# Pair scores of groups: whole-array transposes in every second quad, a return in five parts, a shorter last chain

## The chip, the cores and the metric

The kernel runs on one core of a Trainium2 chip. The metric is the device time of one execution in microseconds; a profile is one further execution with the hardware profiler on.

## The reference

For each of 512 groups of 48 persons, rows of 256 numbers are gathered, all 1128 pairs are multiplied element by element, and each pair gets a gate from a small network and a weighted sum. The gates are a softmax over the pairs.

```python
B, G, D, HID = (512, 48, 256, 30)
first = jnp.sum(first_embed[group][..., 0], axis=1)
v = person_embed[group]
iu, ju = np.triu_indices(G, k=1)
e = v[:, iu, :] * v[:, ju, :]
h = jax.nn.sigmoid(jnp.einsum('bpd,dh->bph', e, W1) + b1)
a = jax.nn.sigmoid(jnp.einsum('bph,ho->bpo', h, W2) + b2)[..., 0]
a_hat = jax.nn.softmax(a, axis=1)
second = jnp.einsum('bpd,bp,d->b', e, a_hat, p)
return jax.nn.sigmoid(first + second) * 2.0 - 1.0
```

Everything is float32.

## The kernel before, in words

The 512 groups are worked in 128 quads of four groups, two quads to an "oct" (three gathered tiles of 128 persons), four quads to a step, eight quads to a block. Each engine has its own instruction stream, written out by hand, and the streams meet only through semaphores; there is no planner.

For one quad, GpSimd gathers the persons' rows (line 322). TensorE transposes them into `members` in PSUM (line 539): every transpose is four matmuls against the identity, each on a tile of 32 columns of the array, and a quad has two chunks of the 256 features, each in a part of 128 persons and one of 64. ScalarE copies `members` to `ringed` (lines 703, 704). Pairs of the 42 "ring" members are products of `ringed` with itself shifted, made by VectorE in three instructions (lines 473, 476, 479) and by GpSimd in one (line 353). TensorE multiplies them by the 31 columns of `weights` (one for the sum with p, 30 for the hidden layer), each half of the pairs in `make_scores` (line 566). Pairs with the first six members don't need products: ScalarE has scaled the weights by those members a block ahead (line 713), and `make_member_scores` (line 578) multiplies `ringed` by them, in 48 short matmuls. ScalarE's tanh makes `hidden` (lines 753, 755). In every second quad `make_gates` (line 589) turns the hidden values of two quads into gates, and ScalarE's tanh reads them once a step (line 765).

TensorE's order for quad q is: ring scores of the first half, gates of the quad before (if any), transposes for quad q + 2, ring scores of the second half, member scores, in some quads a head transpose. Every float32 matmul shows as two records for its two passes, each with a weight load.

SyncE writes the sum rows of each quad and the gate rows of each step to HBM, and later brings them back with one group a partition, into space that the scaled weights no longer use: three quarters of them behind quad 120 (line 274), most of the rest behind quad 125 (line 288). The last 16 groups stay on the chip. ScalarE's `weigh` (line 718) takes the exponential of the gates with its sum, and VectorE multiplies and adds (line 502 for the four sets, line 524 for the last 16 groups), and a chain of small VectorE instructions (lines 513 to 529) makes the totals. The first-order term is a copy (line 497) and a predicated copy (line 498) of `firsts_table`, summed by TensorE (line 666).

SyncE's loop holds the fetches in its order:

```python
if quad == FETCH_EARLY:
    sp.wait_ge(s_hidden, quad + 1)
    fetch(quad, quad // STEP - 1, s_early, ...)
if quad == QUADS - STEP + 1:
    ...
```

Of the kernel before, what the change touches and what calls it, by code (L numbers as in the profile page):

```python
# [5 lines left out]
def group_scores_program(nc, r_group, table, p, w1, b1, w2, b2, sum_rows, gate_rows, out):  # L6

# [26 lines left out]
    P = 128  # L34
# [10 lines left out]
    ROWS = (RN - 1) // 2  # L45
# [6 lines left out]
    QUADS = B // QB  # L52
    CT = P // QB
    U = CH * QB
    SEGS = 3
# [44 lines left out]
    assert ROWS_FIRST < min(ROWS_DVE + ROWS_DVE_LAST) and max(ROWS_DVE) < ROWS and FETCH_EARLY < QUADS - STEP  # L100
# [20 lines left out]
    with ExitStack() as ctx:  # L121
        def sb(name, shape, dt=F32):
            return ctx.enter_context(nc.sbuf_tensor(name, shape, dt))
# [4 lines left out]
        def sem(name):  # L128
            return ctx.enter_context(nc.semaphore(name))
# [25 lines left out]
        firsts = sb("firsts", [P, TILE_ROWS])  # L155
# [62 lines left out]
        s_early, s_late = sem("s_early"), sem("s_late")  # L218
# [15 lines left out]
        def sums_out(quad):  # L234

            in_hbm = min(quad // 2 + 1, (QUADS - STEP) // 2)
            return 16 * (in_hbm + SEGS * (quad // 2 + 1 - in_hbm))

        with nc.Block() as block:
# [5 lines left out]
            def _(sp):  # L245
# [20 lines left out]
                whole = P * (FG - 1)  # L266

                def fetch(quads, steps, done, pieces):

                    for h in range(2):  # L270
                        sp.wait_ge(s_gateout[h], 16 * GATE_DMAS * ((steps + 1 - h) // 2))
                        sp.wait_ge(s_sumout[h], sums_out(quads - 2 + h))
                    for place, rows in pieces:
                        sp.dma_start(place, rows).then_inc(done, 16)

                for quad in range(QUADS - 1):
                    here = hidden[0:P:CT, quad % 2, :]
                    if quad == FETCH_EARLY:
                        sp.wait_ge(s_hidden, quad + 1)
                        fetch(quad, quad // STEP - 1, s_early,  # L280
                              [(dst[:, 0:FG - 1, :], rows[0:whole, :].rearrange("(g p) w -> p g w", p=P))
                               for dst, rows in ((all_gates, gate_rows), (all_sums, sum_rows))])
                    if quad == QUADS - STEP + 1:
                        for h in range(2):
                            sp.wait_ge(s_gateout[h], 16 * GATE_DMAS * ((STEPS - h) // 2))
                            sp.wait_ge(s_sumout[h], 16 * (QUADS - STEP) // 2 + (16 * SEGS if h == 0 else 0))
                        for dst, rows in ((all_gates, gate_rows), (all_sums, sum_rows)):
                            sp.dma_start(dst[0:LATE, FG - 1, :], rows[whole:whole + LATE, :]).then_inc(s_late, 16)
                    sp.wait_ge(s_hidden, quad + 1)
# [26 lines left out]
            def _(pool):  # L316
# [73 lines left out]
                nc.gpsimd.memset(oct_of[:, :], 1.0)  # L390
# [20 lines left out]
            def _(dve):  # L411
# [85 lines left out]
                link(nc.vector.tensor_copy(firsts[:, :], firsts_table[:, :, 0]))  # L497
                nc.vector.copy_predicated(firsts[:, :], from_end[:, :], firsts_table[:, :, 1]).then_inc(s_firsts, 1)
# [17 lines left out]
                link(nc.vector.tensor_scalar(stat[:, FIRST, :], stat[:, FIRST, :], SMALL, None, ALU.mult))  # L516
# [16 lines left out]
            def _(pe):  # L533
# [8 lines left out]
                def transpose_quad(quad):  # L542
                    o = quad // 2
                    slot = o % 2
                    if quad % 2 == 0:
                        pe.wait_ge(s_gath_even[slot], 16 * (GT - 1) * (o // 2 + 1))
                        parts = ((0, 0, P, 0), (1, 0, HALF_TILE, P))
                    else:
                        pe.wait_ge(s_gath_odd[slot], 16 * (o // 2 + 1))
                        parts = ((2, 0, P, HALF_TILE), (1, HALF_TILE, P, 0))  # L550
                    for c in range(CH):
                        for j, p0, p1, col in parts:
                            at = c * QB * G + col
                            last = transpose(members[:, quad % 2, at:at + p1 - p0], gathered[:, slot, j, c * P:(c + 1) * P],
                                             p0, p1)
                    last.then_inc(s_members, 1)
# [71 lines left out]
                for quad in range(QUADS):  # L628
# [17 lines left out]
                    if quad + 2 < QUADS:  # L646
                        transpose_quad(quad + 2)
# [17 lines left out]
                for j in range(GT):  # L665
                    last = nc.tensor.matmul(members[:, 1, 0:2 * STEPS], group_of[:, j, :], firsts[:, j:TILE_ROWS:GT],
                                            start=(j == 0), stop=(j == GT - 1))
# [14 lines left out]
            def _(act):  # L682
# [47 lines left out]
                for quad in range(QUADS):  # L730
# [6 lines left out]
                    if quad == QUADS - 1:  # L737
# [77 lines left out]
```

## Time and profile before

| what | value |
|---|---|
| median of 3 runs | 775.35 us (772.23 to 776.44) |
| profiled execution | 772.51 us, span 770.8 us |
| mean granted TensorE clock | 0.994 of full |
| busy share of the span | VectorE 95%, TensorE 92%, GpSimd 90%, ScalarE 88% |
| TensorE matmul records | 22520, and as many weight loads |
| DMA | 40.86 MB, mean 53 GB/s |

The profiled execution lies 2.8 us below the median. Matmuls overlap one another in the array, so TensorE's busy time counts more than its pace; the time from the start of one group of matmuls to the start of the next says what it costs. "issue" as the end of an idle time means that the engine waited for nothing that the profile shows.

### The profile page before, as it was taken

To read this page: it belongs to the slowest core of one execution; us is meant where nothing else is said; L and a number is where in the kernel's file an instruction comes from. 1 tells how busy PE (TensorE), PEld (TensorE's weight loads), DVE (VectorE), ACT (ScalarE), POOL (GpSimd) and SP (SyncE) were. 2 spreads that over 40 slices of the span, in tenths; PEclk is the share of its full clock that TensorE was granted. 3 is DMA by queue.
4 is the path that set the end of the run, shared out by engine and by line. 5 is a ranking of instruction groups with operands and counts; after the bars stand their busy time and mean duration, and the time that the engine had idled before them with its cause. 6 is when DMAs were issued, how large, how long until landed. Compare 5 with 4: busy or idle time off the path is not lost.

```text
span 770.8 us, 48863 instructions
## 1 busy us (share of the span) xinstructions
PE 711.5 (92%) x22520; PEld 472.6 (61%) x22520; DVE 735.4 (95%) x441; ACT 677.9 (88%) x1675; POOL 696.9 (90%) x362
## 2 busy tenths in 40 slices
PE   3798999999999999999989999999999999999895
PEld 2454666666666666666656656666666666655563
DVE  6989999999999999999999999999999999999896
ACT  3999989999998998999889889999998999999453
POOL 7997998999999999999999999999999999999884
PEclk9999999999999999999999999999999999999999
DMA  4222222222232222222222222222223222122702
GB/s 55 48 50 37 53 50 46 52 51 44 52 58 41 54 50 41 55 49 49 48 45 52 50 52 49 49 51 47 47 48 55 47 47 52 40 53 46 228 19 58
DMA packets 21892, 40.86 MB, mean 53 GB/s; under 512 B 10068, under 2 KB 13288, under 8 KB 21688
## 3 DMA queue, kind: packets, MB, share of 16 engines
q0 software_dynamic: 10368, 28.55, 21.5%
q1 hardware_dynamic: 9872, 9.19, 4.0%
q8 instruction: 177, 2.90, 1.5%
q10 hardware_dynamic: 1448, 0.01, 0.1%
q14 instruction: 27, 0.22, 0.1%
HBM read 33.17 MB, written 4.48 MB: 49 GB/s over the span
## 4 chain that ended last, share of the span: by engine, by line
PE 76%; ACT 10%; issue 7%; POOL 5%; DMA 1%; DVE 0%; another core or an unknown queue 0%; POOLq 0%; DVEq 0%
PE score L566 40%; PE by_member L578 18%; PE members L539 9%; ACT scaled L713 7%; PE gates_of L589 7%; POOL pairs L353 3%; PE by_member L539 2%; POOL gathered L322 2%; ACT hidden L753 1%; ACT hidden L755 1%; DMA heads_rows<-in_table_dram,heads_idx 1%; ACT ringed L703 0%; DMA raw_soon<-in_r_group_dram 0%; POOL heads_rows L336 0%; ACT ringed L704 0%
## 5 line engine op out<-in xcount | busy, mean ns | idle before, releaser
L473 DVE TENSOR_TENSOR pairs<-members,ringed 128x3696 f32<-128x3696 f32 x128 | 512.2, 4002 | 22.4 <-ACT ringed L704 12.8
L353 POOL TENSOR_TENSOR pairs<-ringed 128x1680 f32<-128x1680 f32 (+1 forms) x128 | 477.5, 3730 | 14.2 <-ACT ringed L704 6.4
L566 PE MATMUL score<-pairs,weights 128*32 128x431 f32 x4096 | 440.8, 529 | 7.6 <-issue 5.5
L713 ACT ACTIVATE scaled<-heads,weights 128x192 f32<-128x192 f32 (+1 forms) x992 | 422.2, 635 | 0.0
L578 PEld LDWEIGHTS by_member<-ringed,scaled 128*32 128x32 f32 x12288 | 173.1, 110 | 83.1 <-issue 64.5
L566 PEld LDWEIGHTS score<-pairs,weights 128*32 128x32 f32 x4096 | 144.1, 110 | 116.8 <-issue 107.6
L322 POOL DMA_INDIRECT gathered<-in_table_dram,person_idx x186 | 180.6, 971 | 38.4 <-issue 34.7
L578 PE MATMUL by_member<-ringed,scaled 128*32 128x46 f32 (+4 forms) x12288 | 181.7, 205 | 21.3 <-issue 16.4
L479 DVE TENSOR_TENSOR pairs<-members,ringed 128x1344 f32<-128x1344 f32 (+1 forms) x128 | 191.3, 1495 | 0.0
L753 ACT ACTIVATE hidden<-score,bias 128x862 f32<-128x862 f32 x127 | 127.1, 1001 | 18.3 <-PE score L566 17.9
L539 PEld LDWEIGHTS members<-ident,gathered 128*32 128x32 f32 x4096 | 115.1, 111 | 37.4 <-issue 22.2
L539 PE MATMUL members<-ident,gathered 128*32 128x128 f32 (+1 forms) x4096 | 121.3, 249 | 7.9 <-DMA gathered<-in_table_dram,soon_idx 3.8
L755 ACT ACTIVATE hidden<-by_member,bias 128x267 f32<-128x267 f32 x127 | 62.4, 491 | 35.9 <-PE by_member L539 17.8
L589 PE MATMUL gates_of<-hidden,gate_w 128*32 128x188 f32 x1488 | 76.7, 325 | 7.3 <-ACT heads L759 4.1
L703 ACT COPY ringed<-members 128x384 f32<-128x384 f32 x128 | 67.9, 530 | 14.8 <-PE members L539 14.7
L589 PEld LDWEIGHTS gates_of<-hidden,gate_w 128*32 128x32 f32 x1488 | 55.1, 110 | 41.2 <-ACT heads L759 15.2
L476 DVE TENSOR_TENSOR pairs<-members,ringed 128x168 f32<-128x168 f32 x128 | 41.2, 322 | 0.0
L704 ACT COPY ringed<-members 128x160 f32<-128x160 f32 x128 | 39.0, 305 | 0.0
L539 PE MATMUL by_member<-ident,heads_rows 128*32 128x64 f32 (+1 forms) x512 | 26.2, 261 | 2.4 <-DMA heads_rows<-in_table_dram,heads_idx 1.7
L336 POOL DMA_INDIRECT heads_rows<-in_table_dram,heads_idx x16 | 15.7, 979 | 4.9 <-issue 4.9
L698 ACT COPY firsts_table<-gathered 128x6 f32<-128x6 f32 x64 | 15.2, 237 | 4.4 <-PE members L539 4.4
L765 ACT ACTIVATE gates<-gates_of,bias 128x376 f32<-128x376 f32 x31 | 18.0, 580 | 0.0
(88 smaller groups left out, 92.5 us busy)
## 6 DMA issues: line engine op xcount, KB each, us to landing
gathered<-in_table_dram,person_idx POOLq DMA_INDIRECT x186, 3.6
sum_rows<-hidden SPq DMA_DIRECT2D x124, 17.6 KB
gate_rows<-gates SPq DMA_DIRECT2D x124, 11.8 KB
gate_rows<-gates SPq DMA_DIRECT2D x124, 5.9 KB
scaled<-gate_rows SPq DMA_DIRECT2D x1, 1692.0 KB, 9.7
scaled<-sum_rows SPq DMA_DIRECT2D x1, 1692.0 KB, 13.9
scaled<-gate_rows SPq DMA_DIRECT2D x1, 493.5 KB, 4.0
scaled<-sum_rows SPq DMA_DIRECT2D x1, 493.5 KB, 5.0
```

The lines of the kernel that those rows point to most:

```text
L322: nc.gpsimd.indirect_dma_start(gathered[:, o % 2, j, :], None, table[:, :], bass.IndirectOffsetOnAxis(ap=idx, axis=0)).then_inc(done[o % 2 ...
L353: nc.gpsimd.tensor_tensor(rows_of(quad, k0, ROWS + 1 - k0), repeated(ringed[:, quad % STEP, :, XH:G], ROWS + 1 - k0), ring_from(quad, k0, ...
L473: nc.vector.tensor_tensor(rows_of(quad, 1, ROWS_FIRST), repeated(here[:, :, XH:G], ROWS_FIRST), ring_from(quad, 1, ROWS_FIRST), ALU.mult). ...
L479: nc.vector.tensor_tensor(rows_of(quad, k0, nk), repeated(here[:, :, XH:G], nk), ring_from(quad, k0, nk), ALU.mult).then_inc(s_edve, 1)
L539: last = nc.tensor.matmul(to[x:x + CT, :], rows[:, x:x + CT], ident[:, p0:p1], start=True, stop=True)
L566: last = nc.tensor.matmul(score[CT * t:CT * (t + 1), quad % 2, s, 0:BANK], weights[:, c, :], pairs[:, quad % 2, c, t, s * BANK:(s + 1) * B ...
L578: last = nc.tensor.matmul(by_member[CT * t:CT * (t + 1), col:col + G - 1 - a], scaled_w[:, block % 2, c, a * BG + QB * at + t, :], ringed[ ...
L589: nc.tensor.matmul(gates_of[CT * j:CT * (j + 1), at:at + SIXTH], gate_w[:, s, :], hidden[:, odd, k * SIXTH:(k + 1) * SIXTH], start=(s == 0 ...
L703: nc.scalar.copy(ringed[:, quad % STEP, :, 0:G], here)
L713: last = nc.scalar.activation(to, by, ACT.Copy, scale=weights[:, c, h:h + 1])
L753: nc.scalar.activation(by_ring, score[:, slot, :, 0:BANK], ACT.Tanh, bias=bias1[:, :]).then_inc(s_read, 1)
L755: last = nc.scalar.activation(here[:, 0:MEMBER], by_member[:, 0:MEMBER], ACT.Tanh, bias=bias1[:, :])
```

## The change

Three things change. In quads 0, 2, ... 124 of TensorE's loop, which are those with gates, the transposes for quad q + 2 no longer go through four column tiles: each part is one transpose on the whole array (`nc.tensor.transpose`, 4 instructions a quad in place of 16), the parts of 64 persons with 64 rows. Second, the sums and gates come back in five parts, each with a wait for the rows it needs: 128 groups behind each of quads 120, 121 and 122, 96 groups behind quad 123 and 16 behind quad 125, with a semaphore for each of the first three. Third, in the last stretch, the copy of line 497 and the multiplication of line 516 go (the mask `oct_of` carries the factor), and ScalarE weighs the fourth set ahead of the last tanh, not behind it.

```diff
-                def fetch(quads, steps, done, pieces):
+                def fetch(steps, g, r0, r1, done):
                     for h in range(2):
                         sp.wait_ge(s_gateout[h], 16 * GATE_DMAS * ((steps + 1 - h) // 2))
-                        sp.wait_ge(s_sumout[h], sums_out(quads - 2 + h))
-                    for place, rows in pieces:
-                        sp.dma_start(place, rows).then_inc(done, 16)
+                        sp.wait_ge(s_sumout[h], sums_out(STEP * steps - 2 + h))
+                    for place, rows in ((all_gates, gate_rows), (all_sums, sum_rows)):
+                        sp.dma_start(place[r0:r1, g, :], rows[P * g + r0:P * g + r1, :]).then_inc(done, 16)
...
-                    if quad == FETCH_EARLY:
-                        sp.wait_ge(s_hidden, quad + 1)
-                        fetch(quad, quad // STEP - 1, s_early,
-                              [(dst[:, 0:FG - 1, :], rows[0:whole, :].rearrange("(g p) w -> p g w", p=P))
-                               for dst, rows in ((all_gates, gate_rows), (all_sums, sum_rows))])
+                    sp.wait_ge(s_hidden, quad + 1)
+                    if FETCH_EARLY <= quad < FETCH_EARLY + FG - 1:
+                        fetch(FETCH_EARLY // STEP - 1, quad - FETCH_EARLY, 0, P, s_early[quad - FETCH_EARLY])
+                    if quad == FETCH_EARLY + FG - 1:
+                        fetch(FETCH_EARLY // STEP, FG - 1, 0, LATE - STEP_B, s_late)
                     if quad == QUADS - STEP + 1:
...
+                        fetch(STEPS - 1, FG - 1, LATE - STEP_B, LATE, s_late)
-                    sp.wait_ge(s_hidden, quad + 1)
...
-                nc.gpsimd.memset(oct_of[:, :], 1.0)
+                nc.gpsimd.memset(oct_of[:, :], SMALL)
...
-                link(nc.vector.tensor_copy(firsts[:, :], firsts_table[:, :, 0]))
-                nc.vector.copy_predicated(firsts[:, :], from_end[:, :], firsts_table[:, :, 1]).then_inc(s_firsts, 1)
+                nc.vector.copy_predicated(firsts_table[:, :, 0], from_end[:, :], firsts_table[:, :, 1]).then_inc(s_firsts, 1)
...
-                link(nc.vector.tensor_scalar(stat[:, FIRST, :], stat[:, FIRST, :], SMALL, None, ALU.mult))
...
+                def transpose_whole(to, rows, p0, p1):
+                    return nc.tensor.transpose(to, rows[p0:p1, :], ident[p0:p1, p0:p1])
+
-                def transpose_quad(quad):
+                def transpose_quad(quad, how=transpose):
...
-                        transpose_quad(quad + 2)
+                        transpose_quad(quad + 2, transpose_whole if quad % 2 == 0 else transpose)
...
+                        act.wait_ge(s_late, 64)
+                        weigh(all_gates[0:LATE, FG - 1, :], stat[0:LATE, DEN, FG - 1:FG])
                         act.wait_ge(s_last_score, 3)
                         nc.scalar.activation(by_ring[:, 1, :], score[:, slot, 1, 0:BANK], ACT.Tanh,
                                              bias=bias1[:, :]).then_inc(s_last_hidden, 1)
-                        act.wait_ge(s_late, 32)
-                        weigh(all_gates[0:LATE, FG - 1, :], stat[0:LATE, DEN, FG - 1:FG])
...
-                        act.wait_ge(s_early, 32)
+                        act.wait_ge(s_early[g], 32)
```

## Rows read from the trace of the kernel before

**Rows 1.** Busy time of each engine in two stretches (us from the span's start).

```profile
core 0: us, PE busy (x) PEld busy (x) DVE busy (x) ACT busy (x) POOL busy (x), PEclk, DMA share, GB/s
11.70:80.00 68.30, 56.40 (x1688) 34.33 (x1692) 62.42 (x36) 64.62 (x182) 60.06 (x31) 0.98 0.26 47
80.00:711.00 631.00, 605.79 (x19450) 406.80 (x19440) 619.33 (x333) 584.72 (x1438) 587.53 (x295) 1.00 0.26 49
```

**Rows 2.** Timeline of TensorE in 300 to 325 us: start, length, group.

```profile
312.14 1.17 PE L589 MATMUL gates_of<-hidden,gate_w 128*32 128x188 f32 x24
313.10 0.87 PE L539 MATMUL members<-ident,gathered 128*32 128x128 f32 x32
313.76 1.66 PE L566 MATMUL score<-pairs,weights 128*32 128x431 f32 x16
315.21 1.16 PE L578 MATMUL by_member<-ringed,scaled 128*32 128x47 f32 x96
316.20 1.66 PE L566 MATMUL score<-pairs,weights 128*32 128x431 f32 x16
```

**Rows 3.** Waits in 80 to 711 us: sum, times, longest.

```profile
PE by_member L578 <- issue: 12.0, 27, 1.2
...
DVE pairs L473 <- ACT ringed L704: 7.0, 16, 0.8
...
DVE pairs L473 <- PE score L566: 4.4, 8, 0.8
```

**Rows 4.** The page's DMA queues and DMA issues (last figure: us to landing).

```profile
q8 instruction: 177, 2.90, 1.5%
...
scaled<-sum_rows SPq DMA_DIRECT2D x1, 1692.0 KB, 13.9
...
scaled<-sum_rows SPq DMA_DIRECT2D x1, 493.5 KB, 5.0
```

**Rows 5.** Timeline in 716 to 735 us: the first large halt.

```profile
727.36 2.37 PE L566 MATMUL score<-pairs,weights 128*32 128x431 f32 x10 [3.78 <-issue]
...
733.53 4.01 DVE L473 TENSOR_TENSOR pairs<-members,ringed 128x3696 f32<-128x3696 f32 x1 [4.31 <-PE score L566]
```

**Rows 6.** DMA queues in the stretch 725 to 727 us.

```profile
q8 instruction: 1, 0.02, 3.0%
```

**Rows 7.** The chain that ends last, 754 to 771 us.

```profile
756.48 2.83 issue
```

**Rows 8.** Timelines of TensorE: whole-array transposes, tiled ones, line 666.

```profile
7.10 0.55 PE L614 MATMUL members<-ident,rows_of_persons 96*128 96x96 f32 x2 [7.10 <-DVE rows_of_persons L424]
7.45 0.53 PE L614 MATMUL members<-ident,rows_neg 96*128 96x96 f32 x2
9.47 1.51 PE L539 MATMUL members<-ident,gathered 128*32 128x128 f32 x32 [1.50 <-DMA gathered<-in_table_dram,soon_idx]
...
760.34 1.75 PE L566 MATMUL score<-pairs,weights 128*32 128x431 f32 x15
762.02 0.90 PE L666 MATMUL members<-firsts,group_of 128*128 128x64 f32 x6
...
762.02 0.74 PEld L666 LDWEIGHTS members<-firsts,group_of 128*128 128x128 f32 x6 [0.70 <-issue]
```

**Rows 9.** VectorE's waits in 11.7 to 80 us.

```profile
DVE pairs L473 <- ACT ringed L704: 6.4, 9, 1.3
```

**Rows 10.** Timeline of the tail, 755 to 771 us.

```profile
760.54 3.30 SPq L309 DMA_DIRECT2D last_sums<-scaled  x3
762.15 0.62 ACT L745 ACTIVATE scaled<-score,bias 128x431 f32<-128x431 f32 x1 [1.64 <-PE score L566]
762.67 1.13 ACT L718 ACTIVATE scaled<-scaled 112x1128 f32<-112x1128 f32 x1
764.04 1.33 DVE L502 CUSTOM_DVE_ANT_0 scaled<-scaled 112x1128 f32<-112x1128 f32 x1 [3.55 <-ACT scaled L718]
766.79 0.55 DVE L524 CUSTOM_DVE_ANT_0 last_sums<-last_sums,last_gates 96x376 f32<-96x376 f32 x1
```

More of the change, by code:

```diff
@@ L99, in group_scores_program @@
     assert GATE_ROWS <= GATE_STRIDE and REST * PACK == P and BLOCKS % PACK == 0 and P == QB * BG and 2 * FG * PAIRS + MEMBER + 2 * BANK <= CH * HEAD_ROWS * CT
-    assert ROWS_FIRST < min(ROWS_DVE + ROWS_DVE_LAST) and max(ROWS_DVE) < ROWS and FETCH_EARLY < QUADS - STEP
+    assert ROWS_FIRST < min(ROWS_DVE + ROWS_DVE_LAST) and max(ROWS_DVE) < ROWS and FETCH_EARLY + FG == QUADS - STEP and FETCH_EARLY % STEP == 0
     def rows_dve(quad):
@@ L154, in group_scores_program @@
         firsts_table = sb("firsts_table", [P, TILE_ROWS, 2])
-        firsts = sb("firsts", [P, TILE_ROWS])
         group_of = sb("group_of", [P, GT, P])
@@ L217, in group_scores_program @@
         s_stat, s_last_stat, s_ratio = sem("s_stat"), sem("s_last_stat"), sem("s_ratio")
-        s_early, s_late = sem("s_early"), sem("s_late")
+        s_early, s_late = [sem(f"s_early{g}") for g in range(FG - 1)], sem("s_late")
         s_last_sums = sem("s_last_sums")
@@ L264, in _ @@
                 load_heads(2, BLOCKS, s_raw_later)
-                whole = P * (FG - 1)
-                def fetch(quads, steps, done, pieces):
+                def fetch(steps, g, r0, r1, done):
                     for h in range(2):
                         sp.wait_ge(s_gateout[h], 16 * GATE_DMAS * ((steps + 1 - h) // 2))
-                        sp.wait_ge(s_sumout[h], sums_out(quads - 2 + h))
-                    for place, rows in pieces:
-                        sp.dma_start(place, rows).then_inc(done, 16)
+                        sp.wait_ge(s_sumout[h], sums_out(STEP * steps - 2 + h))
+                    for place, rows in ((all_gates, gate_rows), (all_sums, sum_rows)):
+                        sp.dma_start(place[r0:r1, g, :], rows[P * g + r0:P * g + r1, :]).then_inc(done, 16)
                 for quad in range(QUADS - 1):
                     here = hidden[0:P:CT, quad % 2, :]
-                    if quad == FETCH_EARLY:
-                        sp.wait_ge(s_hidden, quad + 1)
-                        fetch(quad, quad // STEP - 1, s_early,
-                              [(dst[:, 0:FG - 1, :], rows[0:whole, :].rearrange("(g p) w -> p g w", p=P))
-                               for dst, rows in ((all_gates, gate_rows), (all_sums, sum_rows))])
-                    if quad == QUADS - STEP + 1:
[L284 to L288, printed above, removed]
-                    sp.wait_ge(s_hidden, quad + 1)
+                    sp.wait_ge(s_hidden, quad + 1)
[3 more added lines that the diff above has]
+                        fetch(FETCH_EARLY // STEP, FG - 1, 0, LATE - STEP_B, s_late)
+                    if quad == QUADS - STEP + 1:
+                        fetch(STEPS - 1, FG - 1, LATE - STEP_B, LATE, s_late)
                     if quad < QUADS - STEP:
@@ L553, in transpose_quad @@
                             at = c * QB * G + col
-                            last = transpose(members[:, quad % 2, at:at + p1 - p0], gathered[:, slot, j, c * P:(c + 1) * P],
+                            last = how(members[:, quad % 2, at:at + p1 - p0], gathered[:, slot, j, c * P:(c + 1) * P],
                                              p0, p1)
@@ L665, in _ @@
                 for j in range(GT):
-                    last = nc.tensor.matmul(members[:, 1, 0:2 * STEPS], group_of[:, j, :], firsts[:, j:TILE_ROWS:GT],
+                    last = nc.tensor.matmul(members[:, 1, 0:2 * STEPS], group_of[:, j, :], firsts_table[:, j:TILE_ROWS:GT, 0],
                                             start=(j == 0), stop=(j == GT - 1))
```

## The prediction, made before the changed kernel was run

> **What bounds the kernel now.** I read the busy time by stretch first, then the waits, then the timelines of one pair of quads, of the two big halts and of the tail. Between 80 and 711 us VectorE is busy 619.3 of 631 us in 333 instructions, three a quad: 5.58 us a quad, with 11.7 us idle in all [rows 1]. TensorE shows 605.8 us busy, but a busy matmul overlaps the next one, so I count from start to start instead. In the pair of quads at 312 us, which ran without a halt, the gates take 0.96 us (312.14 to 313.10), the transposes 0.66, the ring scores of one half 1.45 and the member scores 0.99 [rows 2]. A pair of quads is four halves of ring scores, two member scores, two transposes and one set of gates: 4 x 1.45 + 2 x 0.99 + 2 x 0.66 + 0.96 = 10.1 us, plus some 0.2 for head transposes, against 2 x 5.65 = 11.3 us between starts (631 us over 56 pairs). So VectorE bounds the steady part, and TensorE has about 1 us in 11 to lose.
>
> What VectorE does lose there, it loses to TensorE's lateness: 7.0 us for the ringed copies (which follow the transposes) and 4.4 us for the scores [rows 3]. TensorE's own halts include 12.0 us in 27 halts in the member scores that nothing but "issue" ended [rows 3]. The reader is to see what those are: all instruction packets are 177 with 2.90 MB [rows 4], and TensorE has 2 x 22520 = 45040 instructions, so they carry 64 bytes each, 256 to a packet of 16 KB. Where 192 short instructions come in 0.99 us, one packet lasts briefly, and the next may not be there.
>
> Two halts are large. The fetch of 2 x 1692 KB that SyncE issues behind quad 120 lands up to 13.9 us later [rows 4]. TensorE halts 3.78 us until 727.36 with no semaphore behind it, an instruction packet comes only in the stretch 725 to 727, and VectorE then stands 4.31 us [rows 5, 6]. The second fetch (two of 493.5 KB, 5.0 us to land) is followed by the same at 756.48: 2.83 us of "issue" on the chain that ends last [rows 4, 7].
>
> **The change, part by part.** The profiled execution took 772.5 us with a span of 770.8 (1.7 around it), 2.8 below the median of 775.35. I sum on the span and take the differences to the median.
>
> *Transposes.* Of quads 0 to 124 every second one (63) swaps 16 matmuls for 4. The old ones show 32 records a quad, two passes each, 0.66 us [rows 2]. The existing whole-array transposes at line 614 show two records for two instructions, so one pass. Two of them, 96 columns each, take 0.35 us from start to start (7.10 to 7.45), 0.17 each, in a stretch where the 32 old records still took 1.51 us [rows 8] against 0.87 later [rows 2], so at about half pace: 0.09 us warm, 0.12 for 128 columns, 0.06 for 64. The whole-array weight load costs (0.74 - 0.19) / 5 = 0.11 by line 666 (six loads; 0.19 is the length of one) [rows 8], and is the floor for the narrow ones: 2 x 0.12 + 2 x 0.11 = 0.46 us. If the 0.17 were full pace already, it would be 2 x 0.23 + 2 x 0.12 = 0.70. Changing from tiles of 32 columns to the whole array costs extra. At line 666 the first whole-array matmul begins at 762.02; the ring scores ahead of it end at 760.34 + 1.75 = 762.09, and in the steady part the following group starts 0.21 before such an end (313.76 + 1.66 against 315.21) [rows 2, 8]. So 0.14 us for the way in, up to 0.25 if the 0.11 of its load is exposed too; the way back is in no row, I take the same (bounds 0 and 0.25). Both ways: 0.46 + 0.28 = 0.74 us against 0.66: +0.1 us a quad, +6 us of TensorE's time in all (bounds -0.2 and +0.5 a quad).
> Against that stand the instructions: 64 become 8, 56 x 63 = 3528 fewer, 7.8% of 45040, and they go where gates, transposes and member scores lie close together. I take half of the 12 to 19 us of halts at "issue": 9 us of TensorE's time (bounds 2 and 15; only the member scores' row is shown). Net TensorE gains some 3 us, all in the quads that are its longer ones (gates). VectorE's 11.7 us idle is the cap; I book **-2.0 us** (bounds +8 and -9). The first 80 us stay: there VectorE waits 6.4 us for ringed copies while ScalarE is busy 64.6 of 68.3 us [rows 1, 9].
>
> The Trainium skill bears on both. "TensorEngine Tiling (Array Packing)", Key Properties, says that changing the tiling mode, not merely the tile, drains the engine; row 762.02 agrees that a change costs something. By that rule the 64-row halves would be modes of their own, which is the rival below. "Runtime: NRT & Kernel Launch", Instruction fetch mechanics, says that blocks hold 16 KiB and that crossing one is mostly hidden; the size agrees with 2.90 MB over 177, the hiding does not with 12.0 us in 27 halts. If it were right, the fewer instructions would be worth nothing and this term would be +2 or so in place of -2, near rival 2.
>
> *Five fetches.* 3.4 MB at once becomes 1.15 MB behind each of quads 120, 121 and 122 and 0.87 behind 123; 0.14 MB comes behind 125. SyncE's waits ahead of each are for rows sent out two quads or more before, so its queue (the sum rows, behind which ScalarE's second tanh waits) is not held. Weighing starts at quad 124, two quads after the third part. One instruction packet can then wait behind 1.15 MB, not 3.4: by the 0.99 MB case it comes some 2.8 us late [rows 7]. TensorE may lag VectorE by about 3 us before VectorE notices (ring scores of one half wait for VectorE and have a quad, less 0.66 and 1.45), and ScalarE is idle half of the time here, so a lag is made good. I book 3.3 of the 4.3 us (bounds 1.0 and 4.4): **-3.3 us**. A fetch as wide per row as before moves the same bytes; nothing else is late.
>
> *Tail.* Only 0.14 MB is fetched behind quad 125. The halt of 2.83 us at 756.5 [rows 7] loses its cause; I leave 0.5 of it. The weighing of the last group moves ahead of the last tanh, into the 1.64 us in which ScalarE waits for the scores [rows 10]; it needs 1.13 + 0.19. So VectorE's last large product no longer starts at 764.04 but when the three others are done. One link goes (about 0.2 us: 765.37 to 766.79 holds seven), and the copy of 0.85 at the start lies where VectorE stands 3.55 us later: nothing by itself, though it keeps the four products early. What is last then is the last row sums: their DMA issues end at 763.84, 1.07 after the last tanh, and I take 1 to 2 us for landing, so 2.2 us behind that tanh; the gates' tanh and exponential also end 2.2 us behind it (762.77 to 765.0). Line 524 would start at 762.77 - 2.83 + 0.5 + 2.3 = 762.8 in place of 766.79: -4.0; I book **-3.9 us** (bounds -1.7, when the halt stays, and -4.4). What follows line 524 is unchanged [rows 10].
>
> Sum: -2.0 - 3.3 - 3.9 = -9.2 us: span 761.6, median 775.35 - 9.2 = **766.1 us**.
>
> **Rivals.**
> 1. Every shape change drains (whole array to 64 rows and back also). The order is 128, 64, 128, 64 rows: five changes, 5 x 0.14 + 0.46 - 0.66 = +0.5 us a quad, 30 us less 9 of relief. TensorE's slack of 1 us a pair minus halts (0.35) takes nearly all; some +6 reach VectorE: 775.35 - 7.2 + 6 = 774. It decides, and the kernel is slower, from about 0.25 us a change: +1.0 us a changed quad, 65 us less 37 of slack and 9 of relief = +19: **787 us**. For it: the 0.14 of the one change seen. Against: the 64-row load is shown nowhere, and nothing in line 614 or 666 costs that much. Chance 0.08 for slower, 0.10 for 774.
> 2. The main loop doesn't move (halts fall elsewhere): 775.35 - 7.2 = **768.2**. Chance 0.12.
> 3. The halts at "issue" are what makes VectorE wait, and go: -9 in place of -2: **759**. Chance 0.10.
> 4. The split doesn't do what it says: four parts in a row keep the DMA so full that each instruction packet comes late, and 756.5 halts anyway: -2.0 - 0 - 1.7: **771.6**. Chance 0.07.
> My forecast has the other 0.53, with a range of 762 to 771.
>
> **How the numbers follow.** A measurement of this kernel tells about 0.5% (3.9 us) from no change, so faster means below 771.5, slower above 779.2. Faster: 0.51 of 0.53, 0.11 of 0.12, 0.10, 0.03 of 0.07, 0.03 of 0.10: 0.78. Slower: 0.08. Same: 0.14. The range of 8 in 10 goes from 760 (most of rival 3 outside) to 774 (rival 1 mostly outside).
>
> **What would show it.** Right: no VectorE wait above 1.5 us around quad 124; no TensorE "issue" above 1 us after 750; line 502's fourth product right behind its third; line 524 within 2.6 us of the end of line 745 (4.0 now: 762.77 to 766.79); 8 records a changed quad and its transposes, start to start, 0.6 to 0.9 us; fewer instruction packets by 13 or 14 (3528 / 256). Wrong: transposes above 1.1 us, ringed waits on VectorE above 15 us in 80 to 711 us, or instruction halts of 2 us between 711 and 733 at several quads.

## The result and the profile after

The change made the kernel slower: 782.46 us median (779.31 to 785.06, 9 runs) against 774.49 (772.23 to 783.75, 9 runs) on the same chip, a ratio of 1.0085 with a 95% interval of 1.006 to 1.0111. The profiled execution took 782.9 us with a span of 781.1, that of before 772.5 with 770.8. So the profiles lie 10.3 us apart in span and the medians 8.0: the profile of before is of one of its shortest executions. In all ratios below, executions of a slower state, in which some of the kernel before fell, are left out.

I cut the span of each profile at the starts of VectorE's large products (the 128x3696 one of each quad), so that the same work stands in each piece. In microseconds:

| kernel | to quad 10 | quad 10 to 120 | quad 120 to the last ring product's end | tail | span |
|---|---|---|---|---|---|
| before | 77.9 | 628.8 | 48.0 | 16.1 | 770.8 |
| after | 78.9 | 641.4 | 46.4 | 14.3 | 781.1 |
| predicted difference | 0 | -2.0 | -3.3 | -3.9 | -9.2 |
| measured difference | +1.0 | +12.6 | -1.6 | -1.8 | +10.3 |

The loss lies in the main loop. The +1.0 ahead of it is not shown to be the transposes': VectorE's first large product starts at 12.55 us where it started at 11.75, before any transpose that the change touches, and it does so at 12.57 in tiled_all, which has none of them. The busy time by stretch of the kernel after, which answers to [rows 1] (columns as there):

```profile
11.70:80.00 68.30, 56.72 (x1536) 34.02 (x1536) 61.66 (x38) 64.60 (x180) 59.05 (x31) 0.98 0.27 46
80.00:711.00 631.00, 618.37 (x17497) 379.68 (x17493) 609.36 (x325) 573.66 (x1406) 577.54 (x290) 1.00 0.27 48
```

VectorE (third figure) is busy 609.36 us where it was 619.33, in as long a stretch: it got through 325 products, not 333. TensorE shows 12.6 us more with 1953 fewer records. The timeline of TensorE and VectorE, 319 to 325 us of the kernel after, shows a quad with gates (against [rows 2]):

```profile
320.68 1.17 PE L584 MATMUL gates_of<-hidden,gate_w 128*32 128x188 f32 x24
321.78 0.99 PE L535 MATMUL members<-ident,gathered 128*128 128x128 f32 x4
...
322.70 1.65 PE L561 MATMUL score<-pairs,weights 128*32 128x431 f32 x16
...
324.49 4.01 DVE L467 TENSOR_TENSOR pairs<-members,ringed 128x3696 f32<-128x3696 f32 x1 [0.82 <-PE score L561]
```

From the start of the gates to the start of the transposes it takes 1.10 us (0.96 before: the way in, 0.14). From the start of the four transposes to the next scores it takes 0.92 us, where 32 records took 0.66. The scores that start at 322.70 end at 324.35, and VectorE, which had been ready for 0.82 us, starts right then. The whole is 0.40 us more in a quad with gates, 63 times: 25 us of TensorE's time. In the quad ahead of this one TensorE had also stood 1.03 us with nothing behind it that the profile shows (same kernel, TensorE's timeline from 308 us):

```profile
316.09 0.25 PE L531 MATMUL members<-ident,gathered 128*32 128x64 f32 x3 [1.03 <-issue]
```

The waits of the kernel after in 80 to 711 us (sum, times, longest), for [rows 3]:

```profile
DVE pairs L467 <- PE score L561: 14.5, 27, 1.4
...
DVE pairs L467 <- ACT ringed L699: 6.7, 17, 0.6
...
PE by_member L573 <- issue: 5.3, 23, 0.4
```

The halts at "issue" fell from 12.0 to 5.3 us, as forecast; the waits of VectorE for scores rose from 4.4 to 14.5, in 27 places that were 8. They are not spread over all quads with gates: 24 of the 27 stand ahead of VectorE's products 12, 16, 20 and so on, every fourth one, behind TensorE's quads 10, 14, 18 and so on; behind the other quads with gates there are 3. The step to such a fourth product takes 6.17 us on average where it took 5.87 before, all the other steps 5.72 where they took 5.66. The page's DMA queues and issues of the kernel after, for [rows 4]:

```profile
q8 instruction: 163, 2.67, 1.4%
...
scaled<-gate_rows SPq DMA_DIRECT2D x3, 564.0 KB, 3.8
scaled<-sum_rows SPq DMA_DIRECT2D x3, 564.0 KB, 5.5
```

14 instruction packets fewer, and a part of the fetch lands in 5.5 us, where the one large fetch took 13.9. But a halt is still there, at quad 126 in place of 124 (timeline of the kernel after, 744 to 757 us, for [rows 5, 7]; SPq is SyncE's queue, and the L273 row is the second half of the third part):

```profile
744.43 0.43 SPq L273 DMA_DIRECT2D scaled<-sum_rows  x1
...
745.67 0.75 PE L531 MATMUL members<-ident,gathered 128*32 128x128 f32 x24 [0.51 <-issue]
...
751.06 0.35 PE L573 MATMUL by_member<-ringed,scaled 128*32 128x42 f32 x14 [2.28 <-issue]
...
756.49 4.01 DVE L467 TENSOR_TENSOR pairs<-members,ringed 128x3696 f32<-128x3696 f32 x1 [2.69 <-PE score L561]
```

One instruction packet arrives in 748 to 750 us, as this halt runs (DMA queues of that stretch, for [rows 6]):

```profile
q8 instruction: 1, 0.02, 2.9%
```

In the tail a new wait stands, for the masks that GpSimd builds for the sums of the firsts. The timeline of the kernel after, 767 to 777 us, for [rows 10]:

```profile
767.28 1.88 POOL L388 TENSOR_SCALAR_AFFINE_SELECT group_of<-group_of 128x384 f32<-128x384 f32 x1
...
769.13 1.21 POOL L390 TENSOR_SCALAR_AFFINE_SELECT oct_of<-oct_of 128x16 f32<-128x16 f32 x1
...
770.40 1.96 POOL L393 TENSOR_SCALAR_AFFINE_SELECT group_of<-group_of 128x384 f32<-128x384 f32 x1
...
772.10 0.62 ACT L742 ACTIVATE scaled<-score,bias 128x431 f32<-128x431 f32 x1 [0.27 <-PE score L561]
772.33 1.21 POOL L395 TENSOR_SCALAR_AFFINE_SELECT oct_of<-oct_of 128x16 f32<-128x16 f32 x1
...
773.69 0.91 PE L661 MATMUL members<-firsts_table,group_of 128*128 128x64 f32 x6 [1.65 <-POOL oct_of L395]
...
774.53 0.83 PE L591 MATMUL gates_of<-scaled,gate_w 128*32 128x376 f32 x6
```

The same four steps of GpSimd in the timeline of the kernel before:

```profile
754.50 0.86 POOL L394 TENSOR_SCALAR_AFFINE_SELECT group_of<-group_of 128x384 f32<-128x384 f32 x1
...
755.32 0.20 POOL L396 TENSOR_SCALAR_AFFINE_SELECT oct_of<-oct_of 128x16 f32<-128x16 f32 x1
...
755.59 1.00 POOL L399 TENSOR_SCALAR_AFFINE_SELECT group_of<-group_of 128x384 f32<-128x384 f32 x1
...
756.55 1.21 POOL L401 TENSOR_SCALAR_AFFINE_SELECT oct_of<-oct_of 128x16 f32<-128x16 f32 x1
```

They took 3.3 us then (754.50 to 757.76) and take 6.3 now (767.28 to 773.54), beside other work of VectorE (its copies before, its weighted products now, which start earlier since the copy of 0.85 us is gone). TensorE stands 1.65 us for them, and the last gates are queued behind those sums.

### The profile page after: what moved, and what is told of

Its sections match the earlier page's. It is cut to its first block, busy times and chain, and to the rows that moved or that the text cites. A ratio compares the mean times of both kernels' runs of the same rounds, so it can differ in the third digit from the quotient of the medians.

```text
span 781.1 us, 45345 instructions
## 1 busy us (share of the span) xinstructions
PE 738.2 (95%) x20756; PEld 452.9 (58%) x20756; DVE 736.8 (94%) x439; ACT 680.2 (87%) x1675; POOL 698.0 (89%) x362
## 4 chain that ended last, share of the span: by engine, by line
PE 88%; ACT 5%; issue 3%; POOL 2%; DMA 1%; DVE 0%; DVEq 0%; POOLq 0%
PE score L561 46%; PE by_member L573 20%; PE gates_of L584 8%; PE members L535 7%; PE members L531 5%; ACT scaled L708 4%; PE by_member L531 2%; DMA gathered<-in_table_dram,soon_idx 1%; POOL pairs L347 1%; ACT hidden L748 1%; ACT hidden L750 0%; DMA raw_soon<-in_r_group_dram 0%; ACT ringed L698 0%; POOL gathered L316 0%; POOL group_of L393 0%
## 5 line engine op out<-in xcount | busy, mean ns | idle before, releaser
L347 POOL TENSOR_TENSOR pairs<-ringed 128x1680 f32<-128x1680 f32 (+1 forms) x128 | 477.1, 3727 | 27.3 <-ACT ringed L699 16.1
L561 PE MATMUL score<-pairs,weights 128*32 128x431 f32 x4096 | 432.0, 529 | 2.4 <-issue 1.1
L573 PEld LDWEIGHTS by_member<-ringed,scaled 128*32 128x32 f32 x12288 | 175.6, 110 | 85.8 <-issue 69.1
L573 PE MATMUL by_member<-ringed,scaled 128*32 128x45 f32 (+4 forms) x12288 | 189.2, 206 | 14.8 <-issue 9.5
L561 PEld LDWEIGHTS score<-pairs,weights 128*32 128x32 f32 x4096 | 132.3, 109 | 117.4 <-issue 109.4
L531 PEld LDWEIGHTS members<-ident,gathered 128*32 128x32 f32 x2080 | 57.9, 111 | 29.8 <-issue 19.2
L535 PE MATMUL members<-ident,gathered 128*128 128x128 f32 x252 | 62.6, 300 | 3.3 <-DMA gathered<-in_table_dram,soon_idx 3.3
L531 PE MATMUL members<-ident,gathered 128*32 128x128 f32 (+1 forms) x2080 | 59.5, 250 | 3.8 <-DMA gathered<-in_table_dram,soon_idx 2.3
L535 PEld LDWEIGHTS members<-ident,gathered 128*128 128x128 f32 x252 | 34.5, 137 | 42.1 <-issue 22.6
```

The lines of the kernel that those rows point to most:

```text
L347: nc.gpsimd.tensor_tensor(rows_of(quad, k0, ROWS + 1 - k0), repeated(ringed[:, quad % STEP, :, XH:G], ROWS + 1 - k0), ring_from(quad, k0, ...
L531: last = nc.tensor.matmul(to[x:x + CT, :], rows[:, x:x + CT], ident[:, p0:p1], start=True, stop=True)
L535: return nc.tensor.transpose(to, rows[p0:p1, :], ident[p0:p1, p0:p1])
L561: last = nc.tensor.matmul(score[CT * t:CT * (t + 1), quad % 2, s, 0:BANK], weights[:, c, :], pairs[:, quad % 2, c, t, s * BANK:(s + 1) * B ...
L573: last = nc.tensor.matmul(by_member[CT * t:CT * (t + 1), col:col + G - 1 - a], scaled_w[:, block % 2, c, a * BG + QB * at + t, :], ringed[ ...
```

## The experiments

All ran beside the kernel before on their own chip, and each ratio is to that. Its median there, over all executions, was 778.7 us for the first four, 780.67 for the next four, 781.85 for the last two. rows128, grouped64 and all128 ran 4 times each, the last two kernels 6 times, the others 10. The pieces of one profile of each, cut as above; executions of one kernel differ by several microseconds, so a difference of 3 us between two pieces may be the execution's:

| kernel | ratio (95% interval) | quad 10 to 120 | 120 to end of products | tail | span |
|---|---|---|---|---|---|
| tiled_all | 0.9967 (0.9934 to 1.0001) | 631.3 | 48.4 | 14.3 | 772.2 |
| whole_only | 1.0038 (1.0015 to 1.0062) | 642.2 | 46.4 | 13.8 | 781.9 |
| rows128 | 0.9906 (0.9874 to 0.9938) | 625.2 | 46.6 | 14.3 | 764.9 |
| odd_quads | 0.9979 (0.9948 to 1.001) | 633.9 | 45.4 | 14.5 | 772.3 |
| grouped64 | 0.9872 (0.979 to 0.9954) | 627.6 | 45.9 | 14.3 | 766.3 |
| masks_early | 0.9918 (0.9874 to 0.9962) | 631.3 | 48.7 | 11.9 | 770.4 |
| small_fetch | 0.9918 (0.9881 to 0.9956) | 634.5 | 43.7 | 13.6 | 769.8 |
| all128 | 0.9814 (0.9744 to 0.9884) | 626.1 | 44.0 | 13.6 | 761.9 |
| all128_one_fetch | 0.9818 (0.9779 to 0.9857) | 625.2 | 46.9 | 16.8 | 767.2 |
| all128_masks | 0.979 (0.9754 to 0.9826) | 628.9 | 43.9 | 13.5 | 763.6 |

**tiled_all:** the change without its transposes.

```diff
-                        transpose_quad(quad + 2, transpose_whole if quad % 2 == 0 else transpose)
+                        transpose_quad(quad + 2)
```

> The changed kernel with the transposes of every quad on column tiles again; the five fetches and the last chain stay as changed. Theory (the whole-array transposes cost the main loop 12.6 us and 1 us at the start, while the fetches gave 1.6 and the tail 1.8): 774.5 - 3.4 = 771 us, VectorE idle about 12 us in 80 to 711 us. Rival (the new fetches or the moved weighing slow the main loop, or the 8% fewer instructions shift it): 778 us or more. Also expected: the tail stays at about 14.3 us from the last ring product to the end.

The main loop is back at 631.3. What is left of the change is worth 0 to 0.7%.

**whole_only:** the kernel before with the whole-array transposes alone.

```diff
-                            last = transpose(members[:, quad % 2, at:at + p1 - p0], gathered[:, slot, j, c * P:(c + 1) * P],
+                            last = how(members[:, quad % 2, at:at + p1 - p0], gathered[:, slot, j, c * P:(c + 1) * P],
...
-                        transpose_quad(quad + 2)
+                        transpose_quad(quad + 2, transpose_whole if quad % 2 == 0 else transpose)
```

> The kernel before with only the transposes of every second quad on the whole array. Theory: 774.5 + 13 = 787 to 788 us, a changed quad's transposes 0.92 us from start to start and 0.14 us more behind the gates. Rival (the loss comes from the parts acting together): below 781 us.

The main loop takes 642.2 us, as in the whole change (641.4). So the transposes carry the loss by themselves, from both sides. Its size is less sure. The forecast was 13 us above the kernel before, and the median, 782.3, is 3.6 above it on that chip. This profile has 3.9 us less than that of before behind quad 120, as neither of the two large halts fell there. If they do fall in most executions of the kernel before, the main loop lost some 7.5 us. The ratios of the change and of tiled_all differ by 1.2%, which is 9 us. So 7 to 9 us is the better estimate, and part of the 12.6 comes of the short execution in which the kernel before was profiled.

**rows128:** the change, but a part of 64 persons is transposed with all 128 rows, into 128 columns; the next part overwrites the surplus.

```diff
-                    return nc.tensor.transpose(to, rows[p0:p1, :], ident[p0:p1, p0:p1])
+                    return nc.tensor.transpose(to, rows, ident[:, :])
...
+                            wide = P if how is transpose_whole else p1 - p0
+                            last = how(members[:, quad % 2, at:at + wide], gathered[:, slot, j, c * P:(c + 1) * P],
```

> The changed kernel, but the parts of 64 persons are transposed with all 128 rows of their tile (128 columns written, the upper 64 overwritten or unused), so no transpose uses 64 rows. Theory 1 (each change of the array's shape, tiles to whole and 128 to 64 rows, leaves a weight load of 0.11 us and some 0.04 uncovered): the four follow at 0.11 us each, the group takes 0.6 us with the way back, time 771 to 774 us. Theory 2 (a transpose's weight load never overlaps the one before, whatever its rows): each takes the 0.26 us that a 128-row one takes now, the group 1.04 us, time 785 us or more.

It streams more columns and is faster. TensorE's timeline in rows128 at 301 us:

```profile
301.43 0.66 PE L535 MATMUL members<-ident,gathered 128*128 128x128 f32 x4
302.02 1.66 PE L562 MATMUL score<-pairs,weights 128*32 128x431 f32 x16
```

0.59 us for the four, against 0.92. This decides against "whole-array transposes are dear" and for "a change of the row count is". The main loop is 16.2 us shorter than after, and 3.6 shorter than before; but this profile (766.76 us) is of the shortest of four executions, and the others took 771.01 to 773.53. By the ratios, taken on two chips, the step from the change to rows128 is 1.8%, some 14 us.

**odd_quads:** the change with its whole-array transposes in the quads without gates.

```diff
-                        transpose_quad(quad + 2, transpose_whole if quad % 2 == 0 else transpose)
+                        transpose_quad(quad + 2, transpose_whole if quad % 2 else transpose)
```

> The changed kernel with the whole-array transposes in the quads without gates and tiled ones in those with gates. TensorE's added work is the same, 0.4 us in each second quad. Theory A (only quads with gates are long enough to set the pace; the others hide 0.4 us): 771 to 775 us. Theory B (TensorE's total per pair sets the pace): 781 to 784 us.

The same group of 0.92 us, as often, costs 2.5 us over tiled_all in the main loop where the change's place costs 10.1. Two kernels with the same TensorE code (tiled_all and small_fetch) lie 3.2 us apart there, so 2.5 can't be told from nothing. The medians agree: 776.56 against 775.35, where whole_only has 782.3. The forecast of 771 to 775 was missed by 1.6.

**grouped64:** the change with its four transposes in the order 128, 128, 64, 64 rows.

```diff
+                    places = [(c, part) for c in range(CH) for part in parts]
+                    if how is transpose_whole:
+                        places.sort(key=lambda place: place[1][2] - place[1][1], reverse=True)
```

> The changed kernel with the same four whole-array transposes in another order: the two of 128 rows first, then the two of 64, so the rows change once and not three times. Theory 1 (each change of rows leaves a load uncovered, 0.15 us): the group of four shrinks from 0.92 to 0.62 us, and the time falls to about 774 us, most of the way to the kernel before. Theory 2 (a 64-row transpose is dear in itself): the group stays above 0.8 us and the time near 782.

The same four instructions in another order. TensorE's timeline in grouped64 at 302 us:

```profile
302.13 0.70 PE L535 MATMUL members<-ident,gathered 128*128 128x128 f32 x4
302.76 1.65 PE L564 MATMUL score<-pairs,weights 128*32 128x431 f32 x16
```

0.63 us: two row changes fewer save 0.29, so 0.15 us a change. That one change is left here, and the group is still only 0.04 longer than the 0.59 of rows128, fits if the two transposes of 64 rows are each some 0.05 shorter than those of 128; no run shows that by itself. The main loop falls to 627.6 us, and the ratio of 0.9872 has a wide interval.

**masks_early:** rows128 with GpSimd's masks made in steps in quads 64 to 96, not at the end.

```diff
+                def masks():
+                    nc.gpsimd.memset(group_of[:, :, :], 1.0)
...
+                    yield
...
+                    if quad >= 64 and quad % 4 == 0:
+                        next(made, None)
```

> The version with 128 rows, and GpSimd builds its masks in nine small steps between quads 64 and 96, not behind the last quad. Theory (in the changed kernel the sums of the first-order terms, and the last gates queued behind them on TensorE, wait for masks that GpSimd builds slowly beside VectorE's four products): from the end of the last ring product to the end 12.5 us in place of 14.3, time 1.8 us below the 128-row version. Rival (the last row sums or the gates' exponential bound the tail anyway): less than 0.5 us.

The tail falls from 14.3 to 11.9 us: the wait for the masks was the last one there. The whole is not faster (medians 772.09 and 771.42 on two chips): the main loop and the end of the products came out 6.1 and 2.0 us longer than in the profile of rows128, which is of the shortest of its four executions. Part of the 2.0 is a halt with a slower TensorE behind it: the granted clock is 0.55 in 741.7 to 745 us (timeline of masks_early, 741 to 745 us):

```profile
741.74 0.44 PE L584 MATMUL by_member<-ringed,scaled 128*32 128x42 f32 x12 [3.65 <-issue]
...
741.97 2.97 PE L572 MATMUL score<-pairs,weights 128*32 128x431 f32 x15
```

**small_fetch:** tiled_all, and each part of the fetch brings back only the first 94 of the 1128 columns; the rest of the stored sums and gates is left out of the result.

```diff
-                        sp.dma_start(place[r0:r1, g, :], rows[P * g + r0:P * g + r1, :]).then_inc(done, 16)
+                        sp.dma_start(place[r0:r1, g, 0:SIXTH // 2], rows[P * g + r0:P * g + r1, 0:SIXTH // 2]).then_inc(done, 16)
```

> The version with tiled transposes everywhere, and each fetch brings only the first 94 of 1128 columns (the rest of the sums and gates is left out). Theory (the halts of TensorE after quad 120 are instruction packets behind the fetched rows): quads 120 to the last product take 44 to 45 us in place of 48.4, no wait of VectorE above 1.2 us there, time 3 to 4 us below the tiled version. Rival (the halts come from where the 256-instruction blocks end): 47 us or more.

48.4 becomes 43.7 us, and no wait of VectorE above 1 us is left behind quad 120. One instruction packet arrives in each stretch of 5 us from 728 to 748 as ever, but TensorE's halts at "issue" in 720 to 765 are 0.6 us at most. This speaks for the fetched bytes as what the instruction packets stand behind. In this pair of profiles they cost 4.7 us even in five parts; all128 brings back all the bytes and takes 44.0 us there, so where a packet falls counts as much.

**all128:** every quad's transposes whole-array with 128 rows. In odd quads `members` lies 64 columns further, and the last part comes first, so that each surplus half is overwritten.

```diff
+    def shift_of(quad):
+        return HALF_TILE if quad % 2 else 0
...
+                    if quad % 2:
+                        order = [order[3], order[0], order[1], order[2]]
...
+                            at = c * QB * G + col + shift
+                            if p0:
+                                at -= p0
```

> All quads' transposes on the whole array with 128 rows. TensorE pays about 0.1 us more in each further quad and has 3500 fewer instructions again. Theory (fewer instruction halts are worth more than 0.1 us a quad): 2 to 4 us below the 128-row version in every second quad, 20% fewer instruction packets than before. Rival (the quads without gates hide their halts, or the way in behind ring scores costs 0.3): no faster than it.

764.08 us median (762.7 to 764.72), 1.9% under the kernel before on its chip, and under rows128 by more than the 2 to 4 us forecast (ratios 0.9814 and 0.9906, two chips). The waits at "issue" in the member scores fall to 1.3 us in 4 halts, and 149 instruction packets are left of 177 (16% fewer; 20% were forecast). The new order for odd quads costs nothing that the profile shows.

**all128_one_fetch:** all128 with the fetches of the kernel before.

```diff
-                def fetch(steps, g, r0, r1, done):
+                def fetch(quads, steps, done, pieces):
...
+                        fetch(quad, quad // STEP - 1, s_early,
+                              [(dst[:, 0:FG - 1, :], rows[0:whole, :].rearrange("(g p) w -> p g w", p=P))
```

> The fastest kernel so far (every transpose whole-array with 128 rows), but sums and gates come back as before, four packs in two large transfers and the rest in two, in place of five parts. Theory (the five parts gain nothing by themselves; what costs after quad 120 is an instruction packet that stands behind fetched rows, whatever their number of parts): the stretch from quad 120 to the last product stays within 1.5 us of the 43.95 us of the five-part version, or moves by one halt (2 to 3 us) in either direction, with a VectorE gap of over 1 us at another place; the whole time 762 to 768 us. Rival (the parts gain what the prediction gave them): the stretch is 3.3 us longer, about 47.3, with a VectorE gap of 3 to 4 us within three quads of the one large fetch, and the whole time about 767.4 us.

Here the rival held: 46.9 us with a wait of 3.10 at quad 124, and in the tail a second halt (timeline of all128_one_fetch, 729 to 759 us):

```profile
729.10 4.01 DVE L476 TENSOR_TENSOR pairs<-members,ringed 128x3696 f32<-128x3696 f32 x1 [3.10 <-PE score L576]
...
755.85 0.98 PE L588 MATMUL by_member<-ringed,scaled 128*32 128x44 f32 x44 [2.52 <-issue]
...
758.68 1.33 DVE L504 CUSTOM_DVE_ANT_0 scaled<-scaled 112x1128 f32<-112x1128 f32 x1 [3.43 <-ACT scaled L728]
```

In these profiles the five parts gain 3.0 us in the stretch and 3.2 in the tail. The medians (768.14 against 765.6 of all128_masks on the same chip, which has the five parts and the early masks) make it 2.5 us. The ratios of all128 and all128_one_fetch alone, 0.9814 and 0.9818 from two chips, can't tell them apart.

**all128_masks:** all128 with the masks of masks_early.

> The fastest kernel so far with the masks of the sums of the firsts made by GpSimd in nine steps in quads 64 to 96, not at the end. Theory (the last sums wait for the masks alone, and main loop and tail are independent but for where the instruction blocks end): the tail falls from 13.62 to about 11.9 us as in the kernel with 128-row parts, the main loop stays within 3 us of 626.1, and the whole time is about 762.3 us less or more one halt (760 to 766). Rival (GpSimd's steps beside VectorE's products slow the loop themselves): the main loop is 4 us or more longer, as it was in that other kernel (631.3 against 625.2), with no larger VectorE gaps than before, and the whole time is 766 us or more.

The tail stays (13.5 against 13.6). In all128 the chain that ends last no longer passes through GpSimd: it goes from the last scores straight to the sums, and the masks are ready 0.6 us earlier (753.86 + 0.19 = 754.05). The chain that ends last in all128, 753 to 756 us:

```profile
753.22 1.45 PE score L570 x15
754.67 0.88 PE members L670 x6
```

The forecast of 11.9 was missed: what masks_early had gained was this kernel's already. The main loop is 2.8 us longer than in all128, inside the spread.

## Why the prediction was wrong, step by step

**The step that failed** is the price of the four whole-array transposes: "2 x 0.12 + 2 x 0.11 = 0.46 us", and with both ways 0.74. It took the weight load of each as hidden behind the one before and had no term for the changes between 128 and 64 rows. Measured, the four and the way out take 0.92 and the way in 0.14, so 1.06 against the 0.66 of before: +0.40 us a quad, not +0.1. The parts come in the order 128, 64, 128, 64 rows, and each change of row count inside adds 0.15 us. All in 128 rows the four and the way out take 0.59, plus 0.14: 0.73. That this is the 0.74 booked is luck in part, as the sum had two transposes of 64 rows where rows128 has four of 128. It was rival 1, at its lower price of 0.14 a change (+0.5 forecast, +0.40 measured).

The Trainium skill, "TensorEngine Tiling (Array Packing)", Key Properties, says that changing the tiling mode drains the engine. This case agrees that a change costs: 0.29 us less for two changes fewer (grouped64 against the change).

**The second step that failed** is the slack. Rival 1 gave such a price only +6 us in VectorE, since "TensorE's slack of 1 us a pair" should take nearly all. The slack is that of a pair, but it isn't where the time was added. By [rows 2], a quad with gates holds 2 x 1.45 + 0.99 + 0.66 + 0.96 = 5.51 us of TensorE's work, against some 5.65 for VectorE's quad; a quad without them 4.55. With 0.40 more the first is 5.9 and passes VectorE's pace, the second doesn't. odd_quads bears this out: the same cost is nearly free there. But the sum is not the whole account, as it would delay VectorE behind every quad with gates, and 24 of the 27 waits stand behind every second of them. VectorE already waited at those places before (7 times, 3.8 us in all), and in the quad shown a halt of 1.03 us came first; what makes these quads the late ones is open. In the quad with gates VectorE's next large product waits for scores that stand right behind the transposes (324.49 above), and what VectorE loses it never makes up, as it bounds the rest. 25 us more on TensorE less 6.7 of halts is 18.5, and 12.6 of it reached the end in these profiles (7 to 9 us by medians and ratios, see whole_only).

**Relief from fewer instructions:** right in kind. 13 or 14 packets fewer were forecast, 14 measured; the halts in the member scores fell by 6.7 us, where 9 of relief in all was booked. The other kernels agree, with a wide spread: 12.0, 18.5 and 14.9 us with 177 packets (before, tiled_all, small_fetch), 2.1 to 6.6 with 163, 1.3 with 149. With the price gone (rows128) the main loop of the profile is 3.6 us shorter than before, where -2.0 was forecast; all128, with 28 packets fewer, is 2.7 us shorter there and best in the whole. Both sizes lie inside what executions of one kernel differ by. The Trainium skill, "Runtime: NRT & Kernel Launch", Instruction fetch mechanics, calls the crossing of a 16 KiB block mostly hidden; the halts of 12.0, 5.3 and 1.3 us with 177, 163 and 149 packets disagree, if they are those of the packets, as their fall with them suggests.

**Five fetches, -3.3 forecast.** The stretch changed by -1.6, but the four kernels with either transposes and either fetch say that it wasn't the parts: 48.0 and 48.4 us with tiled transposes (one large fetch, five parts), 46.4 and 46.4 with the mixed ones. Only with all128 do the parts gain, 46.9 to 44.0. The mechanism is borne out by small_fetch, the sure gain wasn't there: a packet still stands behind a part. Which packets do would depend on where the 16 KB blocks end, which any edit ahead shifts; that is argued from the halts' moving, and no run varies it alone. Nor did the second halt lose its cause, it only changed it: the 2.28 us until 751.06 begin 4.4 us after the third part's second half was issued (748.78 against 744.43), and such a half takes 5.5 us to land. The halt is about as long as the prediction put it behind 1.15 MB (2.8 us), and stands at a place where VectorE felt all of it (2.69).

**Tail, -3.9 forecast, -1.8 measured.** The weighing did move ahead of the last tanh, and the halt at 756.5 did leave the tail. But whole_only, which has the old tail and by chance no large halt in it, takes 13.8 us against 14.3: the shortened chain gained nothing. The forecast had line 524 within 2.6 us of the last tanh's end; it is 776.85 - 772.72 = 4.1. What is late in its place is the masks. I had looked for the next thing late among DMAs and ScalarE, not on GpSimd; masks_early gave back 2.4 us.

Of the signs named, those of the instruction packets and of the fourth product (it starts 0.31 us late, not 3.55) came true. No wait of VectorE stood at quad 124, but one of 2.69 at quad 126; the 0.6 to 0.9 us of the transposes and the two of the tail failed.

**Still open:** why main loops of the same TensorE code differ by up to 6 us (rows128 and masks_early, whose GpSimd steps differ; 3.2 us for tiled_all and small_fetch, which differ only after quad 120). Each was profiled once, and one kernel's executions alone spread this far: those of rows128 by 6.8 us, and those of the kernel before by more.

## What to carry over

Count the changes of a matmul's shape, rows as well as columns, and price each in the order in which the instructions run: padding 64 rows to 128, or grouping like with like, turned a 0.9% loss into a gain of 0.9 to 1.9%. Slack is a property of each kind of iteration: add up both engines' work for the longest kind, with the halts it has, before saying that an added cost is hidden. Profile more than one execution before giving the size of a few microseconds. Gains that hang on where instruction blocks fall are not to be booked from one profile, as the next edit moves them; and when a chain gets shorter, look at every engine that feeds its end.

## What the runs showed of the hardware

- **The price of a row change:** 0.15 us for a change between 128 and 64 rows of whole-array matmuls. At full clock a transpose of 128 rows and 128 columns costs at most 0.59 / 4 = 0.15 us, as the 0.59 holds the way out too.
- **A halt of TensorE can be paid twice, but need not be.** In all128 TensorE waited 0.60 us for gathered rows and then 1.35 us for GpSimd's product until 600.27, and was granted about half its clock for some microseconds behind that; VectorE then stood 2.84 us. The busy time in three stretches of all128 (the granted clock is the figure after the engines'):

```profile
590.00:600.00 10.00, 7.55 (x172) 4.61 (x164) 10.00 (x6) 9.07 (x23) 9.21 (x5) 1.00 0.37 52
600.00:604.00 4.00, 3.73 (x74) 1.73 (x78) 1.16 (x2) 0.57 (x1) 3.83 (x3) 0.57 0.18 37
604.00:614.00 10.00, 10.00 (x267) 5.75 (x257) 9.63 (x6) 9.48 (x26) 9.35 (x6) 1.00 0.29 54
```

and the scores right behind that wait, in its timeline:

```profile
600.27 3.05 PE L570 MATMUL score<-pairs,weights 128*32 128x431 f32 x16 [1.35 <-POOL pairs L350]
```

  Sixteen of them take 3.05 us, not 1.65: the 0.57 is a mean over a stretch that lies mostly at the lower of the two levels (1.2 of 2.4 GHz). The halt of 3.78 us in the kernel before has it too: the granted clock of the next 3 us, 727 to 730, is 0.50, and ten scores took 2.37 us [rows 5]. It doesn't follow from the length of the halt alone. In all128, ahead of VectorE's product 54, TensorE waited the same 0.60 and 1.35 us, ahead of product 86 as much as 1.99, and the granted clock stayed at 1.00 (timeline of all128 at 325 us):

```profile
325.19 1.66 PE L570 MATMUL score<-pairs,weights 128*32 128x431 f32 x16 [1.35 <-POOL pairs L350]
```

  What tells these apart is not shown. all128 has waits of VectorE of 1.4 to 2.8 us at quads 54, 70, 86 and 102, the kernel before none above 1 there; at each TensorE had waited 1.35 to 1.99 us for GpSimd's product, and only at the last did the lower clock add to it.
- **GpSimd's selections take longer beside VectorE's weighted products:** the instruction on a 128x16 tile took 0.20 us beside a copy of VectorE's and 1.21 beside a weighted product, both in the kernel before, and 1.21 twice after; that on 128x384 took 0.86 before and 1.88 after. Beside the pair products of the main loop, in masks_early, they took 0.19 and 0.86 again.
